# Adapter products of five batches in three passes over two-part operands

**Trace summary.** The page is one execution under the profiler, slowest core; times in us unless marked ns, Lnnn a source line. Parts: engine busy times, 40 slices in busy tenths (PEclk is TensorE's granted clock), DMA queues, the critical chain, the costliest instruction groups (busy, mean ns, idle before and its releaser), DMA issues.

```text
span 1239.2 us, 32443 instructions
## 1 busy us (share of the span) xinstructions
PE 1225.8 (99%) x7142; PEld 1055.2 (85%) x7142; DVE 860.6 (69%) x2202; ACT 721.0 (58%) x1952; POOL 674.7 (54%) x741
## 2 busy tenths in 40 slices
PE   8999999999999999999999999999999999999998
PEld 4678888888888888888888888888888888888886
DVE  4656677676677676677676677676676676677665
ACT  3236655666655666655666655666655666665621
POOL 0546566655566655566655566655566655565300
PEclk9999999999999999999999999999999999999999
DMA  8955334344334333434334333334333334333201
GB/s 276 340 183 156 112 90 114 106 111 110 105 95 113 106 110 111 110 90 111 108 110 112 100 99 110 110 107 115 104 96 108 111 107 116 96 103 106 89 27 43
DMA packets 216634, 143.31 MB, mean 116 GB/s; under 512 B 163859, under 2 KB 177052, under 8 KB 216612
## 3 DMA queue, kind: packets, MB, share of 16 engines
q1 hardware_dynamic: 191332, 77.31, 24.5%
q10 hardware_dynamic: 20160, 48.96, 11.1%
q0 software_dynamic: 5120, 16.78, 4.7%
HBM read 134.43 MB, written 8.53 MB: 115 GB/s over the span
## 4 chain that ended last, share of the span: by engine, by line
PE 95%; DMA 1%; SPq 1%; DVE 1%; ACT 1%; issue 1%; POOL 0%; ACTq 0%; POOLq 0%; DVEq 0%
PE b_o L1142 18%; PE bank L1114 18%; PE b_y L1129 14%; PE b_q L1087 14%; PE bank L1135 12%; PE b_kv L1076 7%; PE b_q L1097 2%; PE b_o L743 2%; PE b_kv L560 1%; PE bank L729 1%; DMA adapter<-in_xT 1%; PE b_y L549 1%; DMA x1T_dram<-base_raw 1%; PE bank L549 1%; PE b_kv L1094 1%; PE b_o L549 1%
## 5 line engine op out<-in xcount | busy, mean ns | idle before, releaser
L1268 ACT ACTIVATE P<-P,nb,rstd 128x640 f32<-128x640 f32 x252 | 231.7, 920 | 324.9 <-DVE nb L1396 318.4
L1390 DVE CUSTOM_DVE_ANT_0 P<-bank,mask 128x640 f32<-128x640 f32 x256 | 211.1, 825 | 121.6 <-PE bank L1114 114.1
L1244 ACT ACTIVATE pT_hi<-bank 128x512 fp32r<-128x512 f32 x320 | 179.8, 614 | 58.2 <-PE bank L1135 58.2
L1372 DVE TENSOR_TENSOR pT_lo<-bank,pT_hi 128x512 fp32r<-128x512 f32 x320 | 201.8, 678 | 1.4 <-ACT pT_hi L1244 1.4
L1498 POOL TENSOR_TENSOR oT_lo<-oT,oT_hi 128x512 fp32r<-128x512 f32 x64 | 82.5, 1289 | 196.1 <-ACT oT_hi L1248 196.1
L1135 PEld LDWEIGHTS bank<-ident,P 128*128 128x128 f32 x1280 | 146.5, 140 | 36.2 <-ACT P L1268 18.3
L1135 PE MATMUL bank<-ident,P 128*128 128x128 f32 x1280 | 174.4, 275 | 0.7 <-ACT P L1313 0.7
L1142 PE MATMUL b_o<-pT_hi,v_hi 128*128 128x512 f32 x320 | 138.1, 432 | 1.4 <-DVE pT_lo L1372 1.4
L1087 PE MATMUL b_q<-wg_hi,xT 128*128 (+1 forms) x512 | 138.2, 391 | 0.0
L1142 PE MATMUL b_o<-pT_lo,v_hi 128*128 128x512 f32 x320 | 126.3, 395 | 0.0
L1142 PE MATMUL b_o<-pT_hi,v_lo 128*128 128x512 f32 x320 | 125.6, 393 | 0.0
(11 more groups left out here) (228 smaller groups left out, 2663.4 us busy)
## 6 DMA issues: line engine op xcount, KB each, us to landing
xT<-x1T_dram ACTq DMA_DIRECT2D x62, 512.0 KB, 4.1
wg_raw<-in_wg SPq DMA_DIRECT2D x71, 320.0 KB, 4.1
raw<-in_kT SPq DMA_DIRECT2D x1024, 16.0 KB
bc<-rden_dram SPq DMA_DIRECT2D x64, 256.0 KB, 3.1
mask<-mask_dram ACTq DMA_DIRECT2D x62, 160.0 KB, 4.2
adapter<-in_loraT SPq DMA_DIRECT2D x5, 1024.0 KB, 8.0
x1T_dram<-base_raw ACTq DMA_DIRECT2D x8, 512.0 KB, 4.2
adapter<-in_xT SPq DMA_DIRECT2D x8, 256.0 KB, 9.9
```

Of the source, the lines that this page charges most:

```text
L1244: A.activation(pT_hi[:, k % NPT], bank[(k % 4) // 2][:, 512 * (k % 2):512 * (k % 2) + 512], ACT.Copy).then_inc(s_pth, 1)
L1268: A.activation(P[:, h], P[:, h], ACT.Exp, bias=nb[:, h:h + 1], scale=rstd[:, par, h:h + 1], accum_out=den[:, h:h + 1]).then_inc(s_ex, 1)
L1372: V.tensor_tensor(pT_lo[:, k % NPT], bank[(k % 4) // 2][:, 512 * (k % 2):512 * (k % 2) + 512], pT_hi[:, k % NPT].bitcast(F32), ALU.subtrac ...
L1390: V.tensor_tensor_reduce(out=halves(P[:, h]), in0=bank[h % 2][:, :].rearrange("p (t n) -> p t n", t=2)[:, :, 0:NKEY // 2], in1=halves(mask ...
```

**Starting point.**

| what | value |
|---|---|
| time, median of 3 runs | 1242.05 us (1241.68 to 1243.39) |
| the profiled execution, its own time | 1241.07 us |
| its span in the profile | 1239.2 us |
| TensorE busy over the span | 1225.8 us (99%) |
| VectorE, ScalarE, GpSimd busy | 860.6, 721.0, 674.7 us |
| 14 to 20 us: TensorE busy, granted clock | 5.90 of 6 us, 0.72 of full speed |
| 8 to 14, 14 to 20, 20 to 26 us: DMA share | 0.98, 1.03, 1.05 |
| 32 to 42, 42 to 52 us: TensorE busy, DMA share | 10.00 and 9.21 of 10 us, 0.97 and 1.05 |
| 52 to 62, 62 to 72 us: TensorE, VectorE busy | 10.00 and 10.00, 7.43 and 7.44 of 10 us |
| 1230 to 1239 us: TensorE busy | 5.27 of 9 us |

**Reference program.**

```python
# layer 0, eight batches of 128 tokens, D = 512
w = weight[adapter_ids]                       # one 512x512 adapter per batch
y = jnp.einsum('bsi,boi->bso', x, w)          # the adapter product
logits = jnp.einsum('bsd,ed->bse', y, gate_w) # top 2 of 8 experts, softmax
result = jnp.einsum('bsd,od->bso', y, base_w) + base_b
result = result + SCALING * lora_out          # low-rank experts on y
x = x + result
# layer 1: q, k, v projections with RMS norm and rotary embedding, paged
# attention (8 batches x 8 key heads = 64 units), output projection;
# then the last part, for each batch: product, gate by top 16 keys, product
out = x + ffn(attention(x))
```

**Modification.** For batches 3 to 7 the adapter and x are split into two parts one step ahead of the product, which then takes three passes. The parts are made by ScalarE (hi: two copies of 128x1024, one of 128x512), VectorE (one subtraction of 128x1024) and GpSimd (three of 128x512, first in its step). They lie in tiles that attention uses later. At the start some loads are put in another order, eight matmuls on zeros are added, the mask goes from step 1 to step 2, the table of rows to a later step and one load to the end of the layer. At the end the last result is computed, added and stored in two halves.

```diff
 # sync: the order of the first loads
+        load_w(1)
         sp.dma_start(lg_raw, ...)
-        load_w(1)
-        sp.dma_start(iota8[:, :], ...)
         sp.dma_start(base_raw[:, :, :], ...)
         sp.dma_start(lb_raw, t["loraBT"]).then_inc(s_lb, 16)
+        sp.dma_start(iota8[:, :], ...)
         sp.dma_start(bias, rows(t["base_b"], D)).then_inc(s_bias, 16)
         load_x(0, 0)
+        load_w(2)
+        load_wg(0, 0)
         sp.dma_start(keyno, ...)
...
-        load_w(2)
-        load_wg(0, 0)
 # gpsimd, first in its step
+            if SPLIT <= n + 2 < B:
+                b = n + 2
+                pool.wait_ge(s_ahi, 3 * (b - SPLIT) + 1)
+                for k in range(2):
+                    G.tensor_tensor(a_lo_q[k][:, :], w_raw[b % 3][:, 2 + k], a_hi[1][:, k].bitcast(F32), ALU.subtract).then_inc(s_alp, 1)
+                pool.wait_ge(s_ahi, 3 * (b - SPLIT) + 3)
+                G.tensor_tensor(ax_lo, xT_raw[b % 3], ax_hi.bitcast(F32), ALU.subtract).then_inc(s_alp, 1)
...
-            if n == 2:
+            if n == B - 3:
                 row_table()
 # vector, in the middle of the gate chain, after finish(n - 1)
+            if SPLIT <= n + 2 < B:
+                b = n + 2
+                dve.wait_ge(s_ahi, 3 * (b - SPLIT) + 2)
+                V.tensor_tensor(a_lo, w_raw[b % 3][:, 0:2], a_hi[0].bitcast(F32), ALU.subtract).then_inc(s_alo, 1)
...
-            if n == 1:
+            if n == 2:
                 masks()
 # scalar, after y_copy(n + 1) and ahead of the exponential
+            if SPLIT <= n + 2 < B:
+                b = n + 2
+                act.wait_ge(s_w[b % 3], (b // 3) * 32 + 32 - (16 if b % 3 == 0 else 0))
+                A.activation(a_hi[1], w_raw[b % 3][:, 2:4], ACT.Copy).then_inc(s_ahi, 1)
+                A.activation(a_hi[0], w_raw[b % 3][:, 0:2], ACT.Copy).then_inc(s_ahi, 1)
+                A.activation(ax_hi, xT_raw[b % 3], ACT.Copy).then_inc(s_ahi, 1)
 # tensor
+        def adapter_parts(n):
+            hi = [a_hi[0][:, 0], a_hi[0][:, 1], a_hi[1][:, 0], a_hi[1][:, 1]]
+            lo = [a_lo[:, 0], a_lo[:, 1], a_lo_q[0][:, :], a_lo_q[1][:, :]]
+            pe.wait_ge(s_ahi, 3 * (n - SPLIT) + 3)
+            for m, (x, w) in enumerate(((ax_hi, hi), (ax_hi, lo), (ax_lo, hi))):
...
+                for k in range(KT):
+                    mm = PE.matmul(p_y[:, :], x[:, k], w[k], start=(m == 0 and k == 0), stop=(m == 2 and k == KT - 1))
+            mm.then_inc(s_y, 1)
...
         zeros(14)
         adapter(0)
+        zeros(3)
...
+            if n == 0:
+                zeros(5)
             if n < B - 1:
                 adapter(n + 1)
 # the end: the last result in two halves
+        def last_result():
+            for half in range(2):
+                for m, (i, j) in enumerate(PASSES):
...
+                        mm = PE.matmul(p_last[half], zT[i][:, k], b_w[j][:, k, D // 2 * half:D // 2 * (half + 1)],
+                                       start=(m == 0 and k == 0), stop=(m == 2 and k == KT - 1))
+                mm.then_inc(s_o, 1)
...
+            if n == B - 1:
+                for half in range(2):
+                    part = slice(D // 2 * half, D // 2 * (half + 1))
+                    dve.wait_ge(s_o, n + 1 + half)
+                    V.tensor_tensor(res[n][:, part], p_last[half], x1[:, n, part], ALU.add).then_inc(s_res, 1)
+                return
```

More of the change, by code:

```diff
@@ L140, in layer0, with flat @@
     xT_raw = [own["adapter"][:, 2 * KT + i].rearrange("p (k n) -> p k n", k=KT) for i in range(3)]
+    def flat(a, n):
+        return a.rearrange("p a b c -> p (a b c)")[:, 0:n * D].rearrange("p (k n) -> p k n", k=n)
+    SPLIT = 3
+    a_hi = [flat(own["v_hi"][:, :, :, :], 2), flat(own["v_lo"][:, :, :, :], 2)]
+    a_lo = flat(keep["xT"][:, 1], 2)
+    a_lo_q = [own["qT_hi"], own["qT_lo"]]
+    ax_hi, ax_lo = [own[name][:, 0:D].rearrange("p (k n) -> p k n", k=KT) for name in ("kT_hi", "kT_lo")]
     y = yacc[:, 0]
@@ L192, in layer0 @@
     s_whi, s_wlo = sem("l0_whi"), sem("l0_wlo")
+    s_ahi, s_alo, s_alp = sem("l0_ahi"), sem("l0_alo"), sem("l0_alp")
     s_xb = sem("l0_xb")
@@ L241, in sync @@
         sp.dma_start(ident[:, :], t["ident"]).then_inc(s_ident, 16)
+        load_w(1)
         sp.dma_start(lg_raw, t["lgT"].rearrange("(k p) n -> p k n", p=128)).then_inc(s_low_w, 16)
-        load_w(1)
-        sp.dma_start(iota8[:, :], rows(t["expert"], E0)).then_inc(s_iota, 16)
         sp.dma_start(base_raw[:, :, :], t["baseT"].rearrange("(k p) n -> p k n", p=128)).then_inc(s_base, 16)
         sp.dma_start(lb_raw, t["loraBT"]).then_inc(s_lb, 16)
+        sp.dma_start(iota8[:, :], rows(t["expert"], E0)).then_inc(s_iota, 16)
         sp.dma_start(bias, rows(t["base_b"], D)).then_inc(s_bias, 16)
         load_x(0, 0)
+        load_w(2)
+        load_wg(0, 0)
         sp.dma_start(keyno, t["keyno"].rearrange("(o n) -> o n", o=1).to_broadcast([B, L])).then_inc(s_const, 16)
@@ L281, in sync @@
         sp.wait_ge(s_stT, 32)
-        for u in range(2):
-            load_x1T(sp, dram, keep, u, u)
+        load_x1T(sp, dram, keep, 0, 0)
         sp.wait_ge(s_ids, 32)
@@ L288, in sync @@
         next_x(B - 1, 1)
+        sp.wait_ge(s_y, B)
+        load_x1T(sp, dram, keep, 1, 1)
         sp.wait_ge(s_mst, 16)
@@ L550, in product @@
             return mm
+        def adapter_parts(n):
[3 more added lines that the diff above has]
+            for m, (x, w) in enumerate(((ax_hi, hi), (ax_hi, lo), (ax_lo, hi))):
+                if m == 1:
+                    pe.wait_ge(s_alo, n - SPLIT + 1)
+                    pe.wait_ge(s_alp, 3 * (n - SPLIT) + 2)
+                if m == 2:
+                    pe.wait_ge(s_alp, 3 * (n - SPLIT) + 3)
+                for k in range(KT):
+                    mm = PE.matmul(p_y[:, :], x[:, k], w[k], start=(m == 0 and k == 0), stop=(m == 2 and k == KT - 1))
+            mm.then_inc(s_y, 1)
         def adapter(n):
+            if n >= SPLIT:
+                adapter_parts(n)
+                return
             if n > 0:
@@ L605, in step, with zeros @@
                 project_q()
+        def zeros(count):
+            for _ in range(count):
+                PE.matmul(b_q[:, :], own["mask"][:, 0, 0:128], own["mask"][:, 0, 0:512], start=True, stop=True)
         pe.wait_ge(s_zero, 1)
-        for _ in range(14):
-            PE.matmul(b_q[:, :], own["mask"][:, 0, 0:128], own["mask"][:, 0, 0:512], start=True, stop=True)
+        zeros(14)
         adapter(0)
+        zeros(3)
         pe.wait_ge(s_ident, 16)
@@ L669, in layer1_ffn @@
     p_zT = turned(bank[1][:, 512:1024])
+    p_last = [b_o[:, 0:D // 2], b_kv[:, 0:D // 2]]
     p_o = [b_y[:, :] if n == B - 2 else b_o[:, :] for n in range(B)]
@@ L701, in stores @@
         def stores():
-            for n in range(B):
+            for n in range(B - 1):
                 sp.wait_ge(s_res, n + 1)
                 sp.dma_start(out[n:n + 1].rearrange("o p n -> (o p) n"), res[n]).then_inc(s_out, 16)
-            sp.wait_ge(s_out, 16 * B)
+            for half in range(2):
+                part = slice(D // 2 * half, D // 2 * (half + 1))
+                sp.wait_ge(s_res, B + half)
+                sp.dma_start(out[B - 1:B, :, part].rearrange("o p n -> (o p) n"), res[B - 1][:, part]).then_inc(s_out, 16)
+            sp.wait_ge(s_out, 16 * (B + 1))
         return loads, stores
@@ L731, in inside @@
             mm.then_inc(s_z, 1)
+        def last_result():
+            for half in range(2):
+                for m, (i, j) in enumerate(PASSES):
+                    if half == 0 and m == 2:
+                        pe.wait_ge(s_zlo, B)
+                    for k in range(KT):
+                        if half == 0 and m == 0 and k % 2 == 0:
+                            pe.wait_ge(s_zhi, B + k // 2)
+                        if half == 0 and m == 0 and k == 0:
+                            pe.wait_ge(s_res, B - 2)
+                        mm = PE.matmul(p_last[half], zT[i][:, k], b_w[j][:, k, D // 2 * half:D // 2 * (half + 1)],
+                                       start=(m == 0 and k == 0), stop=(m == 2 and k == KT - 1))
+                mm.then_inc(s_o, 1)
         def result(n, passes=(0, 1, 2)):
@@ L736, in result @@
                     pe.wait_ge(s_zhi, n + 1)
-                    if n > 0 and n != B - 2:
-                        pe.wait_ge(s_res, n if n < B - 1 else n - 1)
+                    if 0 < n < B - 2:
+                        pe.wait_ge(s_res, n)
                 if m == 2:
@@ L782, in rest @@
             turn_z(B - 1)
-            result(B - 1)
+            last_result()
         return turn_y, inside, turn_q, key_scores, rest
@@ L795, in z_hi @@
             act.wait_ge(s_zT, n + 1)
+            if n == B - 1:
+                for half in range(2):
+                    part = slice(KT // 2 * half, KT // 2 * (half + 1))
+                    A.activation(zT[0][:, part], p_zT[:, part], ACT.Copy).then_inc(s_zhi, 1)
+                return
```

(5 more changed lines are left out.)

**Effect.** The kernel now needs 0.53% more time.

The kernel became slower: 1247.77 us (median of 7 runs, 1244.04 to 1250.29) against 1241.06 us for the kernel before (7 runs, 1239.34 to 1243.39), a ratio of 1.0053 with a 95% interval of 1.0042 to 1.0063. The forecast was 1241 us, range 1236.5 to 1245. The profiled execution of the changed kernel took 1245.44 us, span 1243.4 us. It is one of its quicker runs, so its trace shows less than the whole loss.

A forecast was written before the change was run, and what follows sets the result against it. TensorE was taken to set the pace in most of layer 0, with VectorE next in line. The terms -0.7 + 1.4 - 1.0 - 0.7 = -1.0 us gave 1241 us, range 1236.5 to 1245.

The forecast's parts named there:

- VectorE is next in line: Layer 0, steps 2 to 5: VectorE ends 1.0 us late, so most of the products' gain is given back, +1.4 us.
- the first product keeps its 0.69 us: Layer 0, first changed product: with no table before it, it alone can keep its 0.69 us.
- the sentence on the other side: GpSimd's subtractions slow VectorE and ScalarE's copies delay the exponential; 1 us more in each of five steps, 1246 us.
- the forecast's 0.35 us more: Layer 0: each of the four steps with tables (2 to 5) ends some 0.35 us later than before.
- ScalarE's three copies delay the exponential: Part of the slower side: with GpSimd slowing VectorE, 1 us more in each of five steps, 1246 us.
- The change takes 0.69 us from each product: Layer 0: adapter product 2.75 us in place of 3.44 us, five products, 3.4 us at most.
- The new order of loads and the kept clock are worth about 1 us: Before 52 us: about 1 us gained after the 8 matmuls on zeros are paid.
- 0.7 us at the end: End of kernel: last addition and store in halves, and a little of the copy ahead, save together 0.7 us.
- Before 52 us the DMA queues are full: Before 52 us: the chain passes a load of 10.70 us and a store of 7.81 us, which the change doesn't shorten.

**Why the prediction was wrong.**

**Main cause.** GpSimd's three new subtractions of 128x512 in each of five steps, 3.9 us of work in a row (1.3 us each). With them left out, and VectorE's and ScalarE's new work kept, the kernel took 1239.65 us (ratio 0.9981 to the kernel before); with them it took 1247.77 us, 1.0053. That is 8.9 us of the 10 us that all the work on parts costs, for with only the changes at the start and at the end the ratio was 0.9970. With VectorE's subtraction left out instead it took 1247.32 us, 1.0041, which the noise does not set apart from the changed kernel.

**"VectorE is next in line" (it ends 1.0 us late in four steps, +1.4 us): this step failed,** and with it that the first product keeps its 0.69 us. The sum named VectorE as the one giver-back and put GpSimd's work at nothing; GpSimd stood only in the sentence on the other side, as a brake on VectorE (1 us in each of five steps, 1246 us). In the trace most of the miss is at the first product. Its step was to shrink by 0.69 us and took 14.01 in the place of 9.22 us. The four steps with tables took 9.65, 9.62, 11.44 and 9.50 us, where the forecast's 0.35 us more makes 9.57. That three of them are near is luck in part. In the first two the chain was VectorE's, as forecast, but its cast was held by up to 0.9 us and its subtraction by 0.6 us beside GpSimd; in the last it was TensorE's, which ran partly at the lower clock. With GpSimd's subtractions left out VectorE made the logits late by 0.63 us in one step with tables (9.43 us) and not at all in another (8.55 us).

The engine whose share doubled (4.03 to 9.16 us busy of 10) was GpSimd, and it acts in three ways. First, the product of batch 3 had to wait 3.7 us for its parts. GpSimd was behind with an older chunk of the weights when the operands had just landed, and that chunk had waited for ScalarE, which waited for the new operands and made its three copies first. Second, beside GpSimd VectorE's instructions grow: its cast of three columns from 0.17 to 1.24 us, its new subtraction from 1.22 to 1.80 us. The chain through steps 2 to 4 became VectorE's, and the logits waited up to 1.99 us. Third, GpSimd's chunk of the weights comes late, and behind it SyncE's loads of the key pages. In the traces where they were issued less than 5.5 us ahead of the gate chain of step 6, the distance from there to the last gate chain grew from 10.1 to between 12.4 and 13.9 us. The changed kernel's own trace shows the first two; whether the third is in its slower runs no trace tells. Of the 8.9 us, about 3 came back when GpSimd made the parts and TensorE did not wait for them (ratio 1.0029); a new wait of ScalarE for GpSimd in that run can hide some more. How the rest divides between the second and the third way stays open, since the run meant to part them (GpSimd's parts last in its step, not waited for, 1.0055) brought such waits of ScalarE too, 7.3 us in all.

The forecast also feared that ScalarE's three copies delay the exponential. In the changed kernel's trace VectorE never waits for it. The copies act in another way, by what stands behind them, and behind their wait for the operands, in ScalarE's order: the chunk for GpSimd, and the store of x1T (the turned result of a batch). No run left the copies out by themselves or put them last, so what they cost alone is not shown.

On the second way the Trainium skill, page "SBUF — State Buffer", section "Who interferes with whom", says that a VectorE instruction with two inputs in SBUF contends with a GpSimd instruction that reads SBUF, and that the later one is blocked. By that rule the subtraction of 128x1024 and the table work grow when they come second, and GpSimd's work when it does. The trace agrees: 1.22 to 1.80 us, the second table product from 0.68 us alone to 1.77 and 2.05 us, and GpSimd's sum for x from 1.27 to between 1.73 and 2.69 us. The kernel before had such a meeting too, in two of its four steps with tables (1.75 us).

**"The change takes 0.69 us from each product": right.** The product takes 2.77 us in the place of 3.44, and where nothing held it up a step (from one gate chain to the next) took 8.52 to 8.55 us in the place of 9.22. In the changed kernel no step got that short.

**The slow clock was missed.** The forecast counted a wait as its own length. Behind the idle 3.66 us TensorE ran at the lower of its two levels, 1.2 GHz, for about 3.5 us (granted clock 0.50 in each of 38 to 41 us), and again behind the idle stretch of 1.99 us that ended at 71.1 us (0.50 in 72 to 75 us). With 14 matmuls on zeros in the first wait it stayed at full clock, and from the end of the wait to the next gate chain it took 4.50 us in the place of 5.82: 1.3 us for the lower clock. The whole kernel took 3.2 us less by the ratio (1.0027). In the seven timed runs of the changed kernel the mean granted clock went from 0.999 (1244.04 us) to 0.993 (1250.29 us), longest times at the lowest clocks. An estimate from these numbers: a mean clock of 0.995, as in the median run, is 6 us of full speed missing from 1246 us, and 0.999, the median of 31 runs of the kernel before, is 1 us. So up to 5 of the 6.7 us lost can have come by way of the clock. That is no second cause beside the waits, since in the traces the low clock came behind TensorE's gaps.

The Trainium skill, page "TensorE: Matmul & The Clock Gate", section "Why this matters for your kernels", warns of idle gaps between bursts of matmuls that put the clock back to its lower level. The trace agrees, with the idle 3.66 us and the 0.50 behind it; gaps of 2 us went both ways.

**"The new order of loads and the kept clock are worth about 1 us": right in kind, too small.** With only the changes at both ends (every product plain), the product of batch 2 begins 1.55 us sooner (23.16 against 24.71 us), and the gap that the store had left in 42 to 52 us is gone: that step takes 9.22 in the place of 10.26 us. The third term, **0.7 us at the end, was right**: 6.9 us became 6.2. The two ends together were forecast at 1.7 us and measured at 3.0 us by the medians (1238.54 against 1241.58 us) and 3.7 us by the ratio (0.9970).

**"Before 52 us the DMA queues are full": right, and more than was made of it.** Where the first wait was taken away, the following step grew from 9.65 us to 12.8 or more. ScalarE may write the next x1T only when the store of the last has landed, and it issues that store behind its wait for the next batch's operands. With the parts begun at batch 4 and with GpSimd's subtractions left out, the traces have the store issued 0.03 us after the operands landed (at 38.96 and 38.85 us, against 36.33 us with only the ends changed). In the second this left TensorE idle for 3.23 us, with a granted clock of 0.50 in the 6 us behind it. A part of what the first wait costs would have been lost to the store in any case. No run moved the store ahead of that wait.

**What to carry to other kernels.**

Before work is given to an engine that has idle time, follow what stands behind it in its own order, and who waits for that: here an engine that had been busy for 4 of 10 us held up a product, its neighbour's instructions and a chain of loads. A forecast of a gain on the bounding engine should list every engine that gets new work, with its new busy time against the new, shorter step. Test a large change in parts: here the two ends gain 3 to 4 us by themselves, and the part in the middle costs 10 us.

**What the runs showed of the hardware.**

- A VectorE cast of 3 columns took 1.24 us beside a GpSimd subtraction of 128x512 and ended with it; alone it took 0.17 us. That so small an instruction can be held for that long I had not expected.
- The same idle stretch didn't always bring the lower clock. In the changed kernel 1.99 us ahead of 71.1 us were followed by a granted clock of 0.50 for some 3 us; with zeros in the first wait, an idle stretch of 2.0 us ahead of 70.2 us was followed by 1.00 throughout. The gaps of 0.8 us were followed by no fall in either.
- With TensorE busy throughout 32 to 82 us (only the ends changed) ten runs showed a clock of 1.00 and spread over 2.4 us. The changed kernel's seven runs spread over 6.3 us.
